# Attention block in three stages: text tail and image rows in one product, six score banks at the start, and VectorE's side reads written at the head of the next step

## What was changed

Text tail and image rows: the last 32 text columns are written beside the 80 image weights into one tile, `TXF`, turned together by `F` (112 rows), and multiplied by `WV0`, which holds the image values' product with the output weights and, under it, the last 32 rows of the output weights (two more loads). The turns `T_t` and the products with `nTt` are gone. The first batch's tail moves one step ahead (`F` to 28, `x` to 29 and 30), and so do the statistics, the root and the refinement of its first normalisation, whose two halves are now applied in one step (33); the transposes `n1` stay in 35 and 36. Score banks: the first six score tiles of self-attention go to banks 0 to 5, and those after to one of three as before. Side banks: VectorE's reads of a step's last list stand at the head of the next pass of the loop. The core of the diff:

```diff
RHT = TXTAIL + D0 + NIP
+HM = P // D0
+KF = 4 * HEADS + CT
 ST = 2 + D0 + NIP + NIP
...
          7: ("0Q_0_4",), 8: ("0VB",), 9: ("0qm",), 10: ("0VT",), 11: ("0Q_1_0",), 12: ("0VW",), 13: ("0V_1",),
-         14: ("0Vt_1",), 15: ("0Q_1_1",), 16: ("0Q_1_2",), 17: ("0Q_1_3",), 18: ("0Q_1_4",), 22: ("T_m_0",),
-         23: ("T_t_0",), 29: ("F_0",), 30: ("x_0_0",), 31: ("x_0_1",), 35: ("n1_m_0",), 36: ("n1_t_0",),
-         37: ("k_0",), 38: ("q_0",)}
-AT_SELF = {8: ("T_m_1",), 9: ("T_t_1",), 16: ("F_1",), 17: ("x_1_0",), 20: ("x_1_1",), 28: ("n1_m_1",),
-           29: ("n1_t_1",), 56: ("n2_m_0",), 57: ("n2_t_0",), 76: ("K_0",), 77: ("Q_0",), 78: ("V_0",)}
+         14: ("0Vt_1",), 15: ("0Q_1_1",), 16: ("0Q_1_2",), 17: ("0Q_1_3",), 18: ("0Q_1_4",), 21: ("T_0",), 28: ("F_0",),
+         29: ("x_0_0",), 30: ("x_0_1",), 35: ("n1_m_0",), 36: ("n1_t_0",), 37: ("k_0",), 38: ("q_0",)}
+AT_SELF = {8: ("T_1",), 16: ("F_1",), 17: ("x_1_0",), 20: ("x_1_1",), 28: ("n1_m_1",), 29: ("n1_t_1",),
+           56: ("n2_m_0",), 57: ("n2_t_0",), 76: ("K_0",), 77: ("Q_0",), 78: ("V_0",)}
 AT_CROSS = {10: ("n2_m_1",), 11: ("n2_t_1",), 30: ("n3_m_0",), 31: ("n3_t_0",)}
...
         vmask = sb("vmask", [P, 2, P])
-        wo0, wo0t = sb("wo0", [P, C]), sb("wo0t", [CT, C])
-        VW0 = sb("VW0", [4 * HEADS, B, C])
+        wo0, WV0 = sb("wo0", [P, C]), sb("WV0", [KF, B, C])
         nmax0 = sb("nmax0", [P, 5, 4])
...
         f1, f2 = sb("f1", [P, QT, HEADS, NIP]), sb("f2", [P, QT, HEADS, NIP])
-        FT = sb("FT", [4 * HEADS, S])
-        TX = sb("TX", [P, QT, HEADS, D0])
+        FT = sb("FT", [KF, S])
+        TX, TXF = sb("TX", [P, QT, HM, D0]), sb("TXF", [P, QT, KF])
         nmax, den, rden = sb("nmax", [P, 2, 2, QT]), sb("den", [P, 2, 2, QT]), sb("rden", [P, 2, 2, QT])
...
         VB0 = sb0("VB0", [4 * HEADS, B, C])
+        wo0t = sb0("wo0t", [CT, C])
         VT0, VT0t = sb0("VT0", [P, B, 4 * HEADS]), sb0("VT0t", [CT, B, 4 * HEADS])
...
         qH, qL, kH, kL = ([sb(f"{n}0", [P, S], F32R)] for n in ("qH", "qL", "kH", "kL"))
-        sb("pad_a", [P, 1900])
+        sb("pad_a", [P, 2060])
...
         ff_out, x_final, stored = sem("ff_out"), sem("x_final"), sem("stored")
+
+        def score_bank(slot):
+
+            return bank[slot if slot < 6 else slot % 3]
...
             sp.dma_start(wo0t[:, :], A["L0_xattn_W_out"][P:C, :]).then_inc(loaded_w0, 16)
+            for b in range(B):
+                sp.dma_start(WV0[4 * HEADS:KF, b, :], A["L0_xattn_W_out"][P:C, :]).then_inc(loaded_w0, 16)
             for k in range(3):
...
                 pool.wait_ge(tail_ready, 4 * b + 1)
-                pool.tensor_tensor(TX[:, :, :, :], sta[:, b * QT:(b + 1) * QT, :, 2:2 + D0], wide(h2, D0), ALU.mult)\
-                    .then_inc(tx_ready, 1)
+                k, inv = slice(b * QT, (b + 1) * QT), wide(h2, D0)
+                pool.tensor_tensor(TX[:, :, :, :], sta[:, k, 0:HM, 2:2 + D0], inv[:, :, 0:HM, :], ALU.mult)
+                pool.tensor_tensor(TXF[:, :, 4 * HEADS:KF].rearrange("p t (h d) -> p t h d", d=D0),
+                                   sta[:, k, HM:HEADS, 2:2 + D0], inv[:, :, HM:HEADS, :], ALU.mult).then_inc(tx_ready, 1)
...
                 pool.wait_ge(tail_ready, 4 * b + 4)
-                pool.tensor_tensor(f1[:, :, :, :], f2[:, :, :, :], wide(h3, NIP), ALU.mult).then_inc(fn_ready, 1)
+                pool.tensor_tensor(TXF[:, :, 0:4 * HEADS].rearrange("p t (h n) -> p t h n", n=NIP), f2[:, :, :, :],
+                                   wide(h3, NIP), ALU.mult).then_inc(fn_ready, 1)
...
                     split_weights(1, 2 * (k - 31) + 1)
-                if k == 20:
+                if k == 19:
                     tail_text(0)
-                if k == 24:
+                if k == 23:
                     tail_fused(0)
-                if k == 26:
+                if k == 25:
                     tail_shift(0)
-                if k == 28:
+                if k == 27:
                     tail_masked(0)
...
                 elif kind == "0VW":
-                    copy(VW0[:, :, :], ready(act, name)[0:4 * HEADS, 0:2 * C].rearrange("p (b c) -> p b c", b=B))\
+                    copy(WV0[0:4 * HEADS, :, :], ready(act, name)[0:4 * HEADS, 0:2 * C].rearrange("p (b c) -> p b c", b=B))\
                         .then_inc(freed_act, 1)
-                elif kind == "T" and at[0] == "m":
-                    if at[1] == "1":
+                elif kind == "T":
+                    if at[0] == "1":
                         act.wait_ge(nl_ready, 2)
                     copy(nTm[:, :], ready(act, name)).then_inc(freed_act, 1)
-                elif kind == "T":
-                    copy(nTt[0:CT, :], ready(act, name)[0:CT, :]).then_inc(freed_act, 1)
                 elif kind == "F":
-                    copy(FT[:, :], ready(act, name)[0:4 * HEADS, :]).then_inc(freed_act, 1)
+                    copy(FT[:, :], ready(act, name)[0:KF, :]).then_inc(freed_act, 1)
                 elif kind in ("n1", "n2", "n3"):
...
                     evac0(k + 1)
-                if k == 21:
+                if k == 20:
                     tail_root(0)
-                if k == 27:
+                if k == 26:
                     tail_exp(0)
-                if k == 33:
+                if k == 32:
                     norm_root(1, 0)
...
                     act.wait_ge(max_made, s + 1)
-                    act.activation(pr[:, u % 2, h, j, :], bank[s % 3], ACT.Exp, bias=nmax[:, u % 2, h, j:j + 1],
+                    act.activation(pr[:, u % 2, h, j, :], score_bank(s), ACT.Exp, bias=nmax[:, u % 2, h, j:j + 1],
                                    accum_out=den[:, u % 2, h, j:j + 1]).then_inc(exp_made, 1)
...
                 norms0(k)
-                if k == 20:
+                if k == 19:
                     tail_sums(0)
+                if k == 21:
+                    tail_norms(0)
                 if k == 22:
-                    tail_norms(0)
-                if k == 23:
                     tail_scale(0)
-                if k == 25:
+                if k == 24:
                     tail_max(0)
-                if k == 27:
+                if k == 26:
                     tail_masks(0)
+                if k == 30:
+                    norm_stats(0, 0, "x_0_0")
                 if k == 31:
-                    norm_stats(0, 0, "x_0_0")
-                if k == 32:
                     norm_stats(0, 1, "x_0_1")
                     norm_var(0)
+                if k == 32:
+                    norm_refine(1, 0)
                 if k == 33:
-                    norm_refine(1, 0)
                     norm_apply(0, 0)
-                if k == 34:
                     norm_apply(0, 1)
...
                     dve.wait_ge(s_made, s + 1)
-                    dve.tensor_reduce(nmax[:, u % 2, h, j:j + 1], bank[s % 3], AX.X, ALU.max, negate=True)\
+                    dve.tensor_reduce(nmax[:, u % 2, h, j:j + 1], score_bank(s), AX.X, ALU.max, negate=True)\
                         .then_inc(max_made, 1)
...
                 w = z - CROSS_AT
+                if z >= 1:
+                    for name in turns1(z - 1)[2]:
+                        after_turn(name)
                 if 1 <= z <= STEPS1:
...
                     hidden(0)
-                for name in end:
-                    after_turn(name)
...
             done(keys0(make(pe, "K0_0"), 0))
-            pe.wait_ge(loaded_w0, 16 * 4)
+            pe.wait_ge(loaded_w0, 16 * 6)
             taken(pe, "ipT")
...
                 elif kind == "T":
-                    b, cols = int(at[1]), slice(0, P) if at[0] == "m" else slice(P, C)
-                    pe.wait_ge(tx_ready, b + 1)
+                    pe.wait_ge(tx_ready, int(at[0]) + 1)
                     for t in range(QT):
-                        ins = pe.transpose(ps[0:cols.stop - cols.start, t * P:(t + 1) * P],
-                                           TX[:, t, :, :].rearrange("p h d -> p (h d)")[:, cols], ident[:, :])
+                        ins = pe.transpose(ps[:, t * P:(t + 1) * P], TX[:, t, :, :].rearrange("p h d -> p (h d)"),
+                                           ident[:, :])
                 elif kind == "F":
...
                     for t in range(QT):
-                        ins = pe.transpose(ps[0:4 * HEADS, t * P:(t + 1) * P],
-                                           f1[:, t, :, :].rearrange("p h n -> p (h n)"), ident[:, :])
+                        ins = pe.transpose(ps[0:KF, t * P:(t + 1) * P], TXF[:, t, :], ident[:, :])
                 elif kind == "x":
...
                         pe.matmul(o, nTm[:, t], wo0[:, :], start=True, stop=False)
-                        pe.matmul(o, nTt[0:CT, t], wo0t[:, :], start=False, stop=False)
-                        ins = pe.matmul(o, FT[:, t], VW0[:, b, :], start=False, stop=True)
+                        ins = pe.matmul(o, FT[:, t], WV0[:, b, :], start=False, stop=True)
                 elif kind in ("n1", "n2", "n3"):
...
                     freed(pe, f"q_{u}")
```

(6 more changed lines are left out.)

## What the kernel has to compute

```python
scores_t = einsum('bhsd,bhtd->bhst', q, k_t) * attn_scale
probs_t = softmax(scores_t, axis=-1)
text_out = einsum('bhst,bhtd->bhsd', probs_t, v_t)
attn_scores = einsum('bhsd,bhnd->bhsn', q, k_ip) * attn_scale
qsem = l2norm(einsum('bhst,bte->bhse', probs_t, text_ehs))
sem = einsum('bhse,bne->bhsn', qsem, l2norm(ip_ehs))
probs_ip = softmax(attn_scores + 0.5 * sem, axis=-1) * spatial_mask
out = (text_out + einsum('bhsn,bhnd->bhsd', probs_ip, v_ip)) @ W_out + b_out + x
...
n = layer_norm(x, ln1);  x = x + attention(n, n)
n = layer_norm(x, ln2);  x = x + attention(n, context)
x = geglu_ff(layer_norm(x, ln3)) + x
```

## Baseline

| | before |
|---|---|
| time, median of 3 (us) | 735.99 (735.78 to 740.23) |
| profiled execution: time, span (us) | 738.25, 736.5 |
| TensorE: busy, share | 687.0 us, 93% |
| VectorE | 512.7 us, 70% |
| ScalarE | 426.4 us, 58% |
| GpSimd | 338.0 us, 46% |
| chain that ended last | TensorE 53%, VectorE 21%, ScalarE 17%, issue 6%, GpSimd 3% |
| first attention, 60 to 98 us | TensorE 37.2 of 38.0 us busy |
| around the first normalisation, 130 to 150 us | TensorE 16.1 of 20.0, granted clock 0.91 |
| start of self-attention, 165 to 195 us | TensorE 22.9 of 30.0, VectorE 23.8 |
| second batch's tail, 195 to 245 us | TensorE 47.6 of 50.0 us busy |

### Profiler output for the unedited kernel

How to read it: one execution, slowest core, us unless ns; L and a number is a source line. 1 busy time by engine, 2 the same in 40 slices (tenths; PEclk the granted TensorE clock), 3 DMA queues, 4 the chain that set the end, 5 groups by cost and what they waited for, 6 DMA issues and landing times.

```text
span 736.5 us, 13831 instructions
## 1 busy us (share of the span) xinstructions
PE 687.0 (93%) x4596; PEld 500.5 (68%) x4596; DVE 512.7 (70%) x1447; ACT 426.4 (58%) x1388; POOL 338.0 (46%) x416
## 2 busy tenths in 40 slices
PE   6899999777899998999999899999999999999997
PEld 4698998754555655656565555565787788777785
DVE  4786797857877687677787867675576656766552
ACT  5687896645555555556566555564555555555541
POOL 2110052326757474656657475552444545555300
PEclk9999999999999999899999999999999999999999
DMA  3100011010101010101010120000511111110001
GB/s 100 20 1 2 12 29 49 1 48 1 39 0 49 0 48 1 47 0 48 10 38 10 39 67 14 21 1 10 135 53 51 51 51 53 51 51 10 1 1 36
DMA packets 31540, 22.99 MB, mean 31 GB/s; under 512 B 7186, under 2 KB 31246, under 8 KB 31470
## 3 DMA queue, kind: packets, MB, share of 16 engines
q1 hardware_dynamic: 31470, 22.10, 11.1%
HBM read 21.43 MB, written 0.66 MB: 30 GB/s over the span
## 4 chain that ended last, share of the span: by engine, by line
PE 53%; DVE 21%; ACT 17%; issue 6%; POOL 3%; SPq 0%; DMA 0%; DVEq 0%; ACTq 0%; POOLq 0%
ACT pr L773 10%; PE bank L1418 6%; DVE nmax L1144 5%; DVE pT L1137 4%; PE bank L1437 4%; PE bank L1634 4%; PE bank L1592 3%; PE bank L1665 3%; PE bank L1605 3%; PE bank L1659 3%; PE bank L1620 2%; PE bank L1395 2%; PE bank L1549 2%; ACT P L794 2%; PE bank L1422 2%
## 5 line engine op out<-in xcount | busy, mean ns | idle before, releaser
L507 POOL TENSOR_SCALAR pr<-pr,rden 128x512 f32<-128x512 f32 x80 | 147.1, 1839 | 144.3 <-DVE rden L1128 144.1
L773 ACT ACTIVATE pr<-bank,nmax 128x512 f32<-128x512 f32 x160 | 108.6, 684 | 145.3 <-DVE nmax L1144 145.3
L1144 DVE TENSOR_REDUCE nmax<-bank 128x1 f32<-128x512 f32 x160 | 102.4, 682 | 2.0 <-PE bank L1592 1.3
L794 ACT ACTIVATE P<-bank,nmax 128x154 f32<-128x154 f32 x160 | 60.2, 389 | 70.3 <-DVE nmax L1161 70.3
L1605 PE MATMUL bank<-ident,pr 128*128 128x128 f32 x640 | 85.4, 275 | 8.3 <-DVE pT L1137 4.1
L512 POOL TENSOR_TENSOR P<-P,rden 128x616 f32<-128x616 f32 x40 | 48.7, 1216 | 96.6 <-DVE rden L1149 96.6
L1620 PE MATMUL bank<-pT,vS 128*64 128x512 f32 x320 | 87.2, 623 | 1.6 <-ACT oT L613 1.4
L1605 PEld LDWEIGHTS bank<-ident,pr 128*128 128x128 f32 x640 | 74.4, 142 | 18.8 <-POOL pr L507 7.7
L1418 PE MATMUL bank<-GV,PT 128*128 128x162 f32 x320 | 61.6, 315 | 0.3 <-DVE sta L959 0.3
L658 ACT ACTIVATE P<-bank,nmax 128x150 f32<-128x150 f32 x160 | 59.8, 400 | 2.7 <-DVE sta L945 2.6
L1081 DVE SCALAR_TENSOR_TENSOR qL<-bank,qH 128x512 fp32r<-128x512 f32 x40 | 27.7, 692 | 47.9 <-ACT qH L613 47.9
(11 more groups left out here) (268 smaller groups left out, 1640.8 us busy)
## 6 DMA issues: line engine op xcount, KB each, us to landing
w_o<-in_L_xattn_a_wo SPq DMA_DIRECT2D x20, 160.0 KB, 2.3
raw_q<-in_L_xattn_a_wq SPq DMA_DIRECT2D x20, 128.0 KB, 2.0
wkx<-in_L_xattn_a_wk SPq DMA_DIRECT2D x10, 256.0 KB, 2.8
wvx<-in_L_xattn_a_wv SPq DMA_DIRECT2D x10, 256.0 KB, 3.2
rawt_q<-in_L_xattn_a_wq SPq DMA_DIRECT2D x60, 32.0 KB, 1.9
raw_k<-in_L_xattn_a_wk SPq DMA_DIRECT2D x10, 128.0 KB, 2.1
raw_v<-in_L_xattn_a_wv SPq DMA_DIRECT2D x10, 128.0 KB, 2.1
rawt_k<-in_L_xattn_a_wk SPq DMA_DIRECT2D x30, 32.0 KB, 1.8
```

The lines of the kernel that those rows point to most:

```text
L507: pool.tensor_scalar(p, p, rden[:, u % 2, 0, j:j + 1], None, ALU.mult).then_inc(norm_ready, 1)
L773: act.activation(pr[:, u % 2, h, j, :], bank[s % 3], ACT.Exp, bias=nmax[:, u % 2, h, j:j + 1], accum_out=den[:, u % 2, h, j:j + 1]).then_i ...
L794: ins = act.activation(P2[:, w % 3, i, 0:T], bank[s % 3][:, j * T:(j + 1) * T], ACT.Exp, bias=nmax2[:, w % 3, i:i + 1], accum_out=den2[:, ...
L1144: dve.tensor_reduce(nmax[:, u % 2, h, j:j + 1], bank[s % 3], AX.X, ALU.max, negate=True)\
```

## Forecast, written ahead of the run

TensorE was taken to bound the kernel where the change acts. The terms 2.3 + 1.8 + 1.5 + 0.2 summed to 5.8 us, giving 730.2 us, between 726.5 and 734.5.

## On the chip

Change in run time: -0.9%.

The changed kernel took 731.13 us (median of 7 runs, 730.35 to 733.62) against 737.21 us for the kernel before (median of 7, among them the three of the table above). The ratio is 0.991, 95% interval 0.9884 to 0.9935. A second set of 7 runs gave 731.70 us, against 737.65 us for 16 runs of the kernel before, ratio 0.9919 (0.9896 to 0.9942). The profiled execution's span is 730.2 us, against 736.5 us before.

The account below looks back on a forecast made before the run.

Parts of the forecast that it names:

- The products removed: Joined product: each batch loses a transpose group of 0.44 us and four product pairs of 0.46 us, 2.3 us in all.
- The transposes removed: Joined product: one transpose group of 0.44 us less on TensorE per batch, part of the 2.3 us a batch.
- the first batch's share: First batch's removed TensorE work, 2.3 us, said to lie on the chain and so counted in full.
- The second batch: Removed TensorE work beside self-attention: 1.8 of 2.3 us counted as gain.
- The earlier normalisation: TensorE's 2.76 us stand for normalised rows: rows ready about 2 us sooner, 1.5 us counted, VectorE being nearly full.
- The six banks: Self-attention's first three steps: score tiles written without waiting for exponentials, worth 0 to 0.5 us; 0.2 in the sum.
- VectorE's move: Last side banks read at the next step's head: VectorE's instruction order unchanged, given nothing.
- The way to the slower side: Both halves in one step delay VectorE's maxima and sums, TensorE stalls twice, ending near 738.5 us; slower 0.04.

## Review

### Why the prediction was right in its sum, and where its terms were off

The forecast was 730.2 us, 5.8 us less than before, from four terms: 2.3 us for the removed products of the first batch, 1.8 us for those of the second, 1.5 us for the earlier normalisation, 0.2 us for the six banks. The kernel took 731.13 us, 6.1 us less than the 737.21 us measured beside it (the forecast started from 735.99); the profiled spans differ by 6.3 us. The sum is near, but every term was off, and it is near in part by luck. The removed products and the earlier normalisation brought 7.3 us (2.6, 2.7 and 2.0) where 5.6 were forecast; about 0.9 us were then lost in self-attention: 0.49 up to step 4, 0.14 at step 8 and 0.31 at step 61 (6.59 us ahead at step 60, 6.28 at 61), the last with a cause that stays open.

**Main cause.** The joined product, and with it the image products. With this part alone the kernel took 732.97 us against 736.93, ratio 0.9948. The moved steps are the second cause: alone they gave 735.40 us, ratio 0.9977. The six banks alone gave 0.9997, no difference that could be measured. In the traces the parts nearly add: from the first attention's maximum 20 to self-attention's first the changed kernel won 4.68 us, the joined product alone 2.22 (2.61 ahead of its stretch of low clock) and the moved steps alone 2.00.

**The products removed: right, and mis-sized.** The forecast took out of each batch a transpose group of 0.44 us and four pairs of products of 0.46 us, 2.28 us. The trace shows other terms. Each of the two image turns of a batch fell from 2.42 to 1.10 us: 0.92 us by the pairs that are gone, and 0.4 us more since the two pairs over the image weights, 0.47 us each over 80 rows, take 0.27 us over 112. That makes 2.64 us a batch; 2.61 us were measured in the first and 2.71 in the second. The forecast missed the 0.4 us a turn, because it read only the rows of the instructions that go, and not of the one that changes its shape. Whether the row count of these pairs made them cheaper, or that no pair over 32 rows runs ahead of them any more, was not separated.

**The transposes removed: no gain.** With the joined product alone, the kernel was no further ahead behind the steps of the transposes than in front of them: at the first attention's maxima (one to a step, numbered from 0) 0.42 us at number 24, 0.41 at 25, 0.31 at 26. These steps end on VectorE, which refines the tail's norms there. The chain of the kernel with the joined product alone:

```profile
100.33 0.16 DVE h L890
...
100.52 0.25 DVE h L891
...
100.79 0.21 DVE h L892
...
101.03 0.25 DVE h L893
...
101.31 0.78 DVE nmax L951
```

The 0.44 us that TensorE no longer spends there are lost, most of them to a wait for VectorE a little later, where the kernel before has none (us in total, times, longest):

```profile
PE bank L1426 <- DVE sta L967: 0.4, 1, 0.4
```

In the second batch the same: nothing was won between steps 8 and 18 beyond 0.15 us. The statement that the first batch's share lies on the chain failed for this part.

**The second batch: undercounted.** 1.8 of 2.28 us were forecast, as some was expected to be lost in self-attention; 2.71 us came. Ahead of it the changed kernel lost 0.14 us from step 7 to 8, as did each profile with the joined product, and the one with the moved steps alone did not. There the scaling on GpSimd became two instructions: 1.07 and 0.40 us in place of 1.30 us. That this is the cause was not tested.

**The earlier normalisation: right, and larger than forecast.** 1.5 us were forecast, against a stand of TensorE of 2.76 us for the normalised rows. With the moved steps alone the stand was gone and 2.00 us were won up to self-attention's first step; with the joined product alone the stand remained. The stand also had a cost behind it that the forecast did not count. Windows of the kernel before at and behind it (from:to and length, then busy us and instructions of TensorE, its weight loads, VectorE, ScalarE and GpSimd, then TensorE's granted clock, DMA share and GB/s):

```profile
136.00:140.00 4.00, 1.24 (x8) 1.13 (x7) 2.97 (x16) 1.77 (x9) 0.35 (x1) 0.89 0.00 0
140.00:144.00 4.00, 4.00 (x25) 4.00 (x24) 2.49 (x12) 2.61 (x11) 1.65 (x3) 0.68 0.00 0
```

TensorE was busy for 1.24 of 4 us, and in the next 4 us it worked throughout at 0.68 of full speed on average, part of it at 1.2 GHz instead of 2.4. In the changed kernel the clock is 1.00 there. The Trainium skill, page "TensorE: Matmul & The Clock Gate", section "Part 1: The HAM clock gate", says that the clock is set by how busy the engine has been of late, and that there are two levels; the trace agrees, with windows down to 0.50.

But 2.00 us are less than the stand was long. Windows from the first attention's maximum 20 to self-attention's first, the kernel before and then the one with the steps moved alone:

```profile
84.19:157.93 73.74, 67.81 (x487) 63.09 (x485) 56.76 (x308) 53.04 (x227) 24.33 (x51) 0.98 0.13 34
83.94:155.68 71.74, 66.83 (x487) 61.61 (x485) 56.64 (x308) 53.26 (x227) 24.35 (x51) 1.00 0.12 35
```

TensorE's idle time fell by 1.02 us only (5.93 to 4.91), as new stands came in: 0.6 us ahead of the transposes of the image weights and 1.28 us ahead of a later transpose of the attention weights. The other 0.98 us are busy time: as many instructions, 487, ran at a mean clock of 1.00 instead of 0.98.

**The six banks: no gain, for the reason given, and a small loss.** The forecast gave them 0 to 0.5 us, since the maximum of a step stands behind VectorE's scaling. That holds: alone, they left the second to fourth maxima of self-attention 3.90, 7.79 and 10.59 us after the first, exactly as before. What it missed is the other side: TensorE, done early, then stood 3.69 us in one piece, and the scores behind it ran at half clock, which put step 4 back by 0.49 us. The windows of the changed kernel:

```profile
160.00:164.00 4.00, 1.21 (x8) 1.00 (x8) 3.01 (x8) 1.94 (x5) 2.29 (x2) 0.92 0.00 0
164.00:168.00 4.00, 2.45 (x8) 1.67 (x9) 2.64 (x6) 2.00 (x6) 3.05 (x2) 0.50 0.00 0
```

and of the same kernel with needless products that keep TensorE busy through this wait (730.61 us, one run):

```profile
160.00:164.00 4.00, 4.00 (x32) 3.86 (x32) 3.01 (x8) 1.96 (x6) 2.94 (x2) 1.00 0.00 0
164.00:168.00 4.00, 2.53 (x14) 1.59 (x14) 2.39 (x5) 3.12 (x8) 2.63 (x2) 1.00 0.02 4
```

There step 4 lost nothing. But three banks are no cure. With three banks the changed kernel lost 0.71 us from step 0 to 4 (0.49 with six), the joined product alone 1.01 and the moved steps alone 0.94, each at a low clock; the kernel before, measured against which these are losses, had the full clock here. So the loss seems to belong to a start of self-attention in which TensorE has little to do, and not to the banks alone.

**VectorE's move: nothing, by the code.** The forecast gave it nothing. The list went from the end of one pass to the start of the next, and the instructions and waits of every engine are the same as without it; no run has it alone.

**The way to the slower side** was that applying both halves in one step would push VectorE back and bring two stands. It did not come as told. With the steps moved alone, no wait for the normalised rows was left, and 2.00 us were won up to self-attention; but the shorter stands above, 0.6 and 1.28 us, came in for the one of 2.76.

**What stays open.** Between steps 30 and 36 of self-attention a stretch of low clock, from about 284 to 300 us, cost up to 1.8 us in some profiles and not in others. It was long in the first profile of the changed kernel and in that of the kernel before, absent with three banks, and shorter in the second profile of the same changed kernel. In the four profiles in which it was short or absent, another such stretch came between 402 and 412 us, without a loss in the lead. What decides its length was not tried.

### What to carry to other kernels

An operand that is joined to another takes a new price, so read what each shape costs where it stands: here two products over 112 rows took 0.27 us where two over 80 took 0.47 and two over 32 took 0.46, and the product that stayed gave 0.4 of the 1.32 us that each image product lost. A transpose taken out of a step that ends on another engine gave nothing. A step in which the engine stands for a result is worth moving, but shorter stands can take its place: of 2.76 us of standing 1.02 came back, and another 0.98 us of busy time, as the clock did not fall there. Writing ahead into more buffers helps only if the reader was waiting for the data; if not, it gathers the writer's short waits into a long one.

### What the runs showed of the hardware that was not expected

Rows of weight loads, the kernel before and the changed one:

```profile
119.91 0.30 PEld L1501 LDWEIGHTS bank<-VW,FT 80*128 80x128 f32 x2 [0.17 <-issue]
...
160.38 0.19 PEld L1428 LDWEIGHTS bank<-nTh,wh_q 128*128 128x128 f32 x1 [0.36 <-issue]
```

```profile
117.45 0.33 PEld L1507 LDWEIGHTS bank<-WV,FT 112*128 112x128 f32 x2
```

Ahead of the weights of 80 rows, which followed those of 32, the load engine stood 0.17 us for nothing that the profile shows; ahead of those of 112 rows, which followed 128, it did not. A load of 128 rows behind those of 64 had a gap too (0.36 us, the second row), and loads of 96 rows behind those of 128 had none. So few rows are not needed for a gap, and not every change of their number brings one; which changes do was not separated.

TensorE's low clock came in stretches whose place differed between two profiles of the same code: the second profile of the changed kernel had one from 20 to 28 us, which put it 2.59 us behind the kernel before at maximum 20, and the first had none there, though TensorE was busy for 7.00 us of the 8 ahead of it, from 12 to 20 us, in both. A loss or gain of 2 us in a single span can be this; the lead at two points of the timeline, counted as a difference, was the same to 0.01 us (4.68 and 4.67, 2.71 and 2.72).
